# Four tiles' halves of query products summed by accumulating DMA instead of by GpSimd

### What does this kernel compute?

```python
pQ, pK = jax.nn.elu(Q), jax.nn.elu(K)          # 16 heads (h) of 8 components (e, d)
Q1, Q2 = jnp.split(pQ, 2, axis=-1)
K1, K2 = jnp.split(pK, 2, axis=-1)
kv1 = jnp.einsum('bshe,bshd->bsed', K1, V) * SCALE      # sum over heads, per token
kv2 = jnp.einsum('bshe,bshd->bsed', K2, V) * SCALE
w1 = jnp.einsum('bshe,bsed->bshd', Q1, kv1)             # sum over e, per token
w2 = jnp.einsum('bshe,bsed->bshd', Q2, kv2)
attn = w1 - lmb * w2
...   # per-head and per-token norms, a small MLP, layer norm, residual
h = jax.nn.silu(x @ w1.T * s1) * (x @ w2.T * s2)        # 128 -> 512
h = gelu(h @ h1.T * s3); h = gelu(h @ h2.T * s4)        # 512 -> 512, twice
out = x + layernorm(h @ w3.T * s5)
```

### What was edited?

For tiles 0, 4, 6 and 7 the addition of the halves on GpSimd is replaced by a DMA from the upper half to the lower, with addition at the destination, that GpSimd issues in the same place of its order (its list of work is otherwise the same). TensorE waits until the DMA's 16 parts have counted up the semaphore. The helper for the key-value products is not called.

```diff
+    KV_HALVED_BY_DMA = ()
+    W_HALVED_BY_DMA = (0, 4, 6, 7,)
...
+            def w_halves_by_dma(t):
+
+                pool.wait_ge(w_prods_ready, TILES_ON_PE.index(t) + 1)
+                half = H * KV // 2
+                first, second = w_prods[:, t % W_RING, 0:half], w_prods[:, t % W_RING, half:]
+                pool.dma_start(first, second, accum_op=ALU.add).then_inc(w_halved[t], 16)
...
-            w_halves(0); kv_products(4); gains(); scale_w3(); heads(0); centre_w23(); second_queries(3); w_halves(4)
-            rstd_arg("attn", 1); rstd_power("attn", 1); rstd_arg("mid", 0); rstd_power("mid", 0); tokens(2)
-            w_halves(6); w_halves(7); low("gate", 1, 1); low("gate", 1, 2); rstd_arg("tok", 3); rstd_power("tok", 3)
...
+            w_halves_by_dma(0); kv_products(4); gains(); scale_w3(); heads(0); centre_w23(); second_queries(3)
+            w_halves_by_dma(4); rstd_arg("attn", 1); rstd_power("attn", 1); rstd_arg("mid", 0); rstd_power("mid", 0)
+            tokens(2); w_halves_by_dma(6); w_halves_by_dma(7); low("gate", 1, 1); low("gate", 1, 2)
...
-                pe.wait_ge(kv_pair_ready[p], PAIR)
+                pe.wait_ge(kv_pair_ready[p], sum(16 if t in KV_HALVED_BY_DMA else 1 for t in tiles(p)))
...
-                    pe.wait_ge(w_halved[t], 1)
+                    pe.wait_ge(w_halved[t], 16 if t in W_HALVED_BY_DMA else 1)
```

More of the change, by code:

```diff
@@ L532, in w_halves, with kv_halves_by_dma @@
                 take_w_halves(pool, nc.gpsimd, t)
+            def w_halves_by_dma(t):
[3 more added lines that the diff above has]
+                pool.dma_start(first, second, accum_op=ALU.add).then_inc(w_halved[t], 16)
+            def kv_halves_by_dma(t):
+                pool.wait_ge(kv_prods_ready[t], 1)
+                half = KV * H // 2
+                first, second = kv_prods[:, t % KV_RING, 0:half], kv_prods[:, t % KV_RING, half:]
+                pool.dma_start(first, second, accum_op=ALU.add).then_inc(kv_pair_ready[t // PAIR], 16)
             def tokens(p):
@@ L541, in _ @@
             rstd_arg("in", 2); rstd_power("in", 2); rstd_arg("in", 3); second_queries(2); rstd_power("in", 3)
-            w_halves(0); kv_products(4); gains(); scale_w3(); heads(0); centre_w23(); second_queries(3); w_halves(4)
-            rstd_arg("attn", 1); rstd_power("attn", 1); rstd_arg("mid", 0); rstd_power("mid", 0); tokens(2)
-            w_halves(6); w_halves(7); low("gate", 1, 1); low("gate", 1, 2); rstd_arg("tok", 3); rstd_power("tok", 3)
[L545 to L549, removed]
+            w_halves_by_dma(0); kv_products(4); gains(); scale_w3(); heads(0); centre_w23(); second_queries(3)
+            w_halves_by_dma(4); rstd_arg("attn", 1); rstd_power("attn", 1); rstd_arg("mid", 0); rstd_power("mid", 0)
+            tokens(2); w_halves_by_dma(6); w_halves_by_dma(7); low("gate", 1, 1); low("gate", 1, 2)
+            rstd_arg("tok", 3); rstd_power("tok", 3); low("h1", 0, 1); rstd_arg("attn", 2); rstd_power("attn", 2)
+            low("h1", 0, 3); rstd_arg("mid", 2); low("h1", 1, 0); rstd_power("mid", 2); rstd_arg("attn", 3)
+            rstd_power("attn", 3); low("h1", 1, 3); low("h1", 1, 2); rstd_arg("mid", 3); rstd_power("mid", 3)
+            rstd_arg("ffn", 0); rstd_power("ffn", 0); low("gate", 2, 0); low("gate", 2, 2); low("gate", 3, 0)
+            low("h1", 2, 3); low("h1", 3, 2); low("h1", 3, 3); rstd_arg("ffn", 1); rstd_power("ffn", 1)
+            rstd_arg("ffn", 2); rstd_power("ffn", 2)
         @block.scalar
```

### What does the profiler show before the change?

One profiled execution on the slowest core, in us unless ns is written; L12 is line 12 of the kernel. 1 busy time (PEld: TensorE's weight loads), 2 busy tenths in 40 slices (PEclk: granted clock), 3 DMA queues, 4 the chain that ended last, 5 costly groups with the idle time before them and its releaser, 6 DMA issues.

```text
span 99.2 us, 2017 instructions; the slowest of 8 cores (96.0 to 99.2 us)
## 1 busy us (share of the span) xinstructions
PE 90.9 (92%) x706; PEld 84.7 (85%) x706; DVE 62.6 (63%) x156; ACT 71.9 (73%) x200; POOL 38.8 (39%) x67
## 2 busy tenths in 40 slices
PE   5899999999999999799999999999999999999500
PEld 5765579999998799599999999999999999999500
DVE  0275899999998997898992454559895332011020
ACT  0535999399799498999999995986989256435900
POOL 5065000899704707075046655835430105303000
PEclk9999999999999999999999999999999999999985
DMA  2867899998100000000000000000100000010120
GB/s 58 245 58 152 202 289 377 420 400 367 66 3 0 7 0 0 0 3 0 7 0 0 0 0 0 7 0 3 53 0 3 7 0 0 0 53 0 57 60 2
DMA packets 4028, 7.18 MB, mean 72 GB/s; under 512 B 432, under 2 KB 2352, under 8 KB 3760
## 3 DMA queue, kind: packets, MB, share of 16 engines
q1 hardware_dynamic: 3152, 6.29, 18.9%
q10 hardware_dynamic: 864, 0.74, 3.6%
HBM read 3.88 MB, written 0.52 MB: 44 GB/s over the span
## 4 chain that ended last, share of the span: by engine, by line
PE 78%; ACT 9%; DMA 4%; DVE 1%; issue 1%; POOL 1%; DVEq 0%
PE ps L1082 16%; PE ps L1084 15%; PE ps L991 11%; PE ps L1063 8%; PE ps L1006 7%; PE ps L980 6%; PE ps L1100 5%; DMA columns_sb<-in_columns 4%; ACT L614 3%; PE ps L1028 2%; PE ps L959 2%; PE ps L966 2%; PE ps L1041 1%; PE ps L1042 1%; ACT attn_sq L665 1%
## 5 line engine op out<-in xcount | busy, mean ns | idle before, releaser
L728 ACT ACTIVATE h_act<-ps,columns_sb 128x256 f32<-128x256 f32 x32 | 14.3, 474 | 7.5 <-PE ps L1084 7.4
L1082 PE MATMUL ps<-h_act_hi,h_hi 128*128 128x256 f32 x64 | 16.2, 289 | 0.0
L1082 PE MATMUL ps<-gate_act_hi,h_hi 128*128 128x256 f32 x64 | 16.0, 290 | 0.0
L1084 PE MATMUL ps<-h_act_lo,h_hi 128*128 128x256 f32 x64 | 15.7, 281 | 0.0
L1084 PE MATMUL ps<-gate_act_lo,h_hi 128*128 128x256 f32 x64 | 15.4, 280 | 0.0
L991 PE MATMUL ps<-kv_prods,ident 128*128 128x128 f32 x128 | 15.0, 277 | 0.0
L991 PEld LDWEIGHTS ps<-kv_prods,ident 128*128 128x128 f32 x128 | 14.6, 192 | 0.4 <-DVE kv_prods L328 0.4
L614 ACT ACT_TABLE_LOAD x9 | 11.5, 1283 | 3.2 <-issue 3.1
L1082 PEld LDWEIGHTS ps<-h_act_hi,h_hi 128*128 128x128 f32 x64 | 12.1, 189 | 0.2 <-DVE x L884 0.2
L1082 PEld LDWEIGHTS ps<-gate_act_hi,h_hi 128*128 128x128 f32 x64 | 12.0, 188 | 0.2
L1084 PEld LDWEIGHTS ps<-h_act_lo,h_hi 128*128 128x128 f32 x64 | 12.1, 189 | 0.0
(11 more groups left out here) (120 smaller groups left out, 198.0 us busy)
## 6 DMA issues: line engine op xcount, KB each, us to landing
h_full<-in_h_t SPq DMA_DIRECT2D x2, 1024.0 KB, 11.1
h_hi<-h_full SPq DMA_DIRECT2D x2, 1024.0 KB, 6.3
f_full<-in_f_t SPq DMA_DIRECT2D x1, 512.0 KB, 6.8
f_hi<-f_full SPq DMA_DIRECT2D x1, 512.0 KB, 7.9
out<-x SPq DMA_DIRECT2D x3, 128.0 KB, 2.1
w_sb<-in_w SPq DMA_DIRECT2D x1, 320.0 KB, 7.5
xs<-in_x ACTq DMA_DIRECT2D x2, 128.0 KB, 3.5
xs<-in_x ACTq DMA_DIRECT2D x1, 256.0 KB, 3.6
```

Source lines behind the costliest of these rows:

```text
L728: nc.scalar.activation(act_full[name][:, p % 2, j, :], bank(name, p, j)[:, 0:PTOK], ACT.Gelu, scale=scale[:, j:j + 1]).then_inc(full_ready ...
L1082: nc.tensor.matmul(to, w_hi[what][:, w_at], act_hi[source][:, p % 2, k, :], start=(k == 0), stop=False)
L1084: last = nc.tensor.matmul(to, w_hi[what][:, w_at], act_lo[source][:, p % 2, k, :], start=False, stop=(k == NC - 1))
```

### How fast was the old version?

| | us |
|---|---|
| median of 3 runs | 100.92 |
| lowest, highest | 100.25, 101.74 |
| the profiled execution's own time | 101.13 |
| span of its slowest core, from first to last instruction | 99.2 |
| TensorE busy in it | 90.9 (92%) |
| VectorE, ScalarE, GpSimd busy | 62.6, 71.9, 38.8 |
| DMA before | 4028 packets, 7.18 MB |

### Did it help?

Run time went up by 14.6%.

The kernel takes 116.84 us (median of 4 runs, 115.39 to 118.52) against 101.06 us before (median of 4, 100.25 to 101.74): 1.146 times the time before, with a 95% interval of 1.135 to 1.158, slower by 14.6%. Executions in which the cores of one die ran disturbed, or that took over 1.5% longer than the fastest of the same kernel, are left out of all ratios, though the medians hold them; the changed kernel's other two took 116.14 and 115.39 us.

What follows compares the result with a forecast made beforehand. The prediction took TensorE to bound the kernel where the change acts. It added 3.1 us for tile 0, 1.0 for tile 4 and 1.0 for tiles 6 and 7, 5.1 us in all, giving 106.0 us, range 102.8 to 110.5.

Steps and rivals of the forecast that it cites:

- the landing of tile 0's DMA: Tile 0's 256 KB transfer beside the weight traffic: 5.0 us, landing at about 24.0 us, so TensorE stalls 3.1 us.
- TensorE's lower clock behind the waits: A lower clock after the stall, named only as a reason for the range's upper end, with no size in the sum.
- That the wait for tile 0 passes in full: At tile 0's sums, the rest of TensorE's order stands behind, so the whole 3.1 us stall reaches the kernel time.
- That part of tile 4's delay is absorbed: Tile 4's DMA takes about 3.0 us, its sums come 1.7 us later; the chain runs over ScalarE, 1.0 us passes.
- Tiles 6 and 7: Two DMAs issued from 43.55 us on land at about 46.6 and 47.6 us, adding 1.0 us more.
- That relief of GpSimd gains nothing: Four additions of 1.27 us, 5.1 us of GpSimd's time, are removed, but GpSimd's own time ends nothing there.
- The strongest way to the other side: Short issue, tile 0 landing within 2.1 us, later ones too; time stays at 101.2 us (within 2%: chance 0.11).

### Why was the prediction wrong?

The direction was right and the size a third of it: 106.0 us with a range to 110.5, against 116.84 measured. Two steps failed most: the landing of tile 0's DMA was taken as 5.0 us and took 7.2 to 9.9, and TensorE's lower clock behind the waits was put at nothing in the sum.

**The main cause.** TensorE waits for DMAs that land later than GpSimd's additions were done, and tile 0's is most of it: with that one tile added on GpSimd again, the kernel took 107.12 us, 1.062 times the time before instead of 1.146. Core 4, the slowest of the trace, has a span longer by 15.8 us than the same core before. Of these, 6.0 us are waiting for tile 0 (the prediction had 3.1), 2.3 us waiting for tile 4 and 2.9 us for tiles 6 and 7 (it had 1.0 each), and 4.4 us are slower sums behind the waits for tiles 0 and 4 (it had nothing).

**The landing of tile 0: mis-sized.** The prediction took 5.0 us from issue to landing, from a load of 134 KB that had taken 5.6 us early on and a quiet store of 128 KB that had taken 2.1. It took 7.2 to 9.9 us over the eight cores, and the first sums began 5.8 to 8.5 us later than before. Two things were missing. The first is the traffic: with the weight loads that ran beside it and all weight copies held back until it had landed, TensorE's sums began 3.6 to 3.7 us after the issue on every core. On core 0 VectorE was busy for the whole 3.4 us of the landing, so waiting for VectorE is not what makes it long. With only the weight copies within SBUF held back for it the kernel took 111.34 us, 1.094 times the time before, and tile 0 landed in 3.5 to 5.4 us. The row of 5.6 us had been read for a small load from HBM, but a new transfer in this stretch stands beside copies of 0.5 and 1 MB. The rows with the copies' own landings stood on the page before and were the better guide:

```profile
h_hi<-h_full SPq DMA_DIRECT2D x2, 1024.0 KB, 6.3
f_hi<-f_full SPq DMA_DIRECT2D x1, 512.0 KB, 7.9
```

By the Trainium skill ("DMA: Bandwidth & Descriptors", "Queues, rings and completion order") each DMA engine alternates between the queues that have work, a whole packet at a time. The trace agrees in that the queues share the engines: 7.2 to 9.9 us loaded against about 3.4 quiet. Why the copies cost so much more than the loads, no run shows.

The second is the addition. With plain copies in its place, which leave out half of the products, the kernel took 111.58 us, and a quiet landing 2.4 us instead of 3.4. Tile 0's landing fell by about 2 us, to 5.5 to 7.6. The estimate of 3.0 us for a quiet accumulating DMA was made from a plain store of half the size. The Trainium skill's fit for one GpSimd-issued DMA (same page, "Anatomy of one DMA — SWDGE (gpsimd) path") is 2.0 us and the bytes over 436 GB/s, which gives an estimate of 2.6 us for 256 KB. The plain copy's 2.4 us is near it; the accumulating one's 3.4 us is above it.

**That the wait for tile 0 passes in full: right, and more than in full.** The clock stood in the prediction only as a reason for a wider range. On core 4 the granted clock was 0.66 of full speed in the sums after the wait, the first part of them at 1.2 GHz and the rest at 2.4, and they took 8.31 us instead of 5.52; over the cores 7.04 to 8.31. With TensorE kept busy by products of zeros for about as long as it would have waited, seven cores took 5.60 us, and the kernel took 113.68 us in each of two runs against 116.14 and 115.39. The fill gave back about 2 us (there is no interval for it), and the prediction's sum had no term for it. The Trainium skill ("TensorE: Matmul & The Clock Gate", "What's actually happening") has the throttled state as the default that activity releases. The fall behind TensorE's 6.11 us of idle time on core 4, and the rise in the middle of the sums that followed, agree.

**That part of tile 4's delay is absorbed: wrong.** The prediction had tile 4's result 1.7 us late and let 1.0 us through, as the chain of waits ran over ScalarE there. TensorE waited 2.2 us, on two of the eight cores the sums took 1.6 us more at the lower clock, and nothing was absorbed. The chain did run over ScalarE, but ScalarE's fixed order has the squares of these very sums in the middle of that chain. ScalarE's timeline of core 4, before and after:

```profile
36.30 0.27 ACT L665 ACTIVATE attn_sq<-ps 128x128 f32<-128x128 f32 x1
36.46 0.20 ACT L665 ACTIVATION_READ_ACCUMULATOR attn_sq<-ps 128x1 f32 x1
36.55 0.38 ACT L610 ACTIVATE attn_sq<-ps 128x256 f32<-128x256 f32 x1
```

```profile
45.22 0.20 ACT L682 ACTIVATION_READ_ACCUMULATOR attn_sq<-ps 128x1 f32 x1
49.17 0.38 ACT L627 ACTIVATE attn_sq<-ps 128x256 f32<-128x256 f32 x1 [3.75 <-PE ps L1023]
```

Before, the squares followed with no idle time, so the sums had come in time but with little to spare. Now ScalarE stands idle for 3.75 us in front of them, with the squares for the first pair's next norm behind.

**Tiles 6 and 7: too small.** The prediction let 1.0 us through. TensorE waited 1.2 to 1.3 us for tile 6 and 0.2 to 1.5 us for tile 7, together 1.6 to 2.7 us. Tile 6's sums began 3.5 to 3.7 us after its issue and tile 7's, whose DMA was issued 1.3 us later, 3.6 to 4.8 us, where about 3 us had been forecast. On core 4 the chain of waits has:

```profile
56.84 4.73 DMA w_prods<-w_prods
```

**That relief of GpSimd gains nothing: right.** The issues cost it 0.86 to 1.07 us each against 1.27 us for an addition, and with all four the kernel is slower, not faster.

**The strongest way to the other side**, a landing within 2.1 us beside the weights, was far off: even a quiet plain copy of this size took 2.4 us.

### What carries over to other kernels?

An addition of 1.3 us on an engine with idle time is a poor thing to give to a DMA when its result is wanted at once: the accumulating DMA of 256 KB took 3.4 us quiet and 7.2 to 9.9 us beside bulk copies and loads, and still occupied the issuing engine for 0.9 to 1.1 us. If a small urgent DMA has to run there, hold back bulk transfers that nobody needs yet; here one wait ahead of the weight copies cut the loss from 14.6% to 9.4%. Price a wait of TensorE as the wait and the slower work behind it; here the waits of 6 to 8 us were followed by sums that took 1.5 to 2.8 us longer. And before letting a delay be absorbed, look for its reader in every engine's fixed order, not only for the engine that the chain names.

### What did the runs show of the hardware?

- The same 256 KB within SBUF, issued by GpSimd, took 2.4 us from issue to landing as a copy (issue 0.54 to 0.78 us) and 3.4 us with addition (issue 0.86 to 1.07 us), on quiet engines. The page of the profile counts 320 and 576 packets for four, and 2.6% and 5.3% of the engines' time.
- Idle times of TensorE of 1.9 to 3.4 us lowered its clock on some cores and not on others. With the weight loads and copies held back, a wait of 1.94 us on core 7 was followed by sums of 7.22 us (granted clock 0.76) and one of 1.96 us on core 5 by 5.59 (1.00). With tile 0 added on GpSimd again, core 4 waited 3.35 us for tile 4 and its sums took 2.02 us, no more than before the change. What decides it is not settled.
- VectorE's product of keys and values that ran beside GpSimd's at 19 us took 3.44 us in the changed kernel and 1.39 before, while GpSimd's took 2.24 there and 2.95 before (on core 3). Alone, VectorE's takes 1.22, so it was 2.2 us longer, the length of GpSimd's. The Trainium skill ("SBUF — State Buffer", "SBUF: two separate sides") describes a port pair of the two engines that the one that starts first holds for a whole instruction. The lengths agree with that; the starts in the trace lie within 0.1 us, so which engine was first is not shown. It did not delay the first sums here: VectorE was done with tile 3's halves at 25.8 us, and TensorE was waiting for tile 0 until 28.4.
